# Paired query groups, one key projection, and two-bank maxima in a three-stage transformer block

### What is the reference?

```python
# x: (16, 256, 128)
def first_attention(x):              # 16 query heads, 4 key/value heads, head size 64
    h = dynamic_conv(x)              # 3-tap depthwise conv, gated per batch element
    q, k, v = h @ w_q.T, h @ w_k.T, h @ w_v.T        # k, v: each head serves 4 query heads
    scores = q k^T / 8, in 4 chunks of 64 keys       # softmax inside each chunk
    w = softmax(scores, axis=-1)
    out = sum_c(sum(w_c) * (w_c @ v_c)) / (sum_c sum(w_c) + 1e-9)
    return out @ w_o.T
x = layernorm(x + first_attention(x))
x_in = x
for l in range(2):                   # 8 heads of 64, window 64 with look-back, rotary, l2norm
    x = x + local_attention(shift_token(x), l) @ wo[l]
    x = x + gated_mlp(layernorm(shift_token(x)), l)
return layernorm(x_in + x)
```

### Which lines change?

The host no longer doubles each key head: the key weights are `w_k` transposed, and one projection of a batch element gives all four key heads, two neighbours side by side on the two halves of the partitions. The query weights are permuted so that the query heads of the same two neighbouring groups lie on the same halves. The scores of two steps (both groups of a pair) are issued together, alternating between the halves, and both now wait for the subtraction of the step before the pair. The PSUM banks are allocated as pairs, and VectorE's maxima and subtractions take two banks in one instruction, in the first attention and in the two layers.

```diff
-    pre = [("xT", 0), ("gate", 0), ("k", 0), ("q", 0), ("q", 1), ("k", 1), ("xT", 1)]
-    stride = {"xT": PAIR, "gate": PAIR, "k": 2 * PAIR, "q": 4 * PAIR, "v": PAIR, "o": A_STEPS, "out": A_SLOTS}
-    return SharedBanks(order, pre, stride, ("o", "out"), pre_places=[0, 1, -2, -1, 0, 1, -2])
+    pre = [("xT", 0), ("gate", 0), ("k", 0), ("q", 0), ("q", 1), ("xT", 1)]
+    stride = {"xT": PAIR, "gate": PAIR, "k": PAIR, "q": 4 * PAIR, "v": PAIR, "o": A_STEPS, "out": A_SLOTS}
+    return SharedBanks(order, pre, stride, ("o", "out"), pre_places=[0, 1, -2, -1, 0, 1])
...
-    2: ([("q", 4, 0, 1), ("q", 4, 1, 1)], [("k", 2, 0, 1)]),
-    3: ([("out", 1, 0, 0)], [("k", 2, 1, 1)]),
+    2: ([("q", 4, 0, 1), ("q", 4, 1, 1)], [("k", 1, 0, 1)]),
+    3: ([("out", 1, 0, 0)], []),
...
-        banks = [ctx.enter_context(nc.psum_tensor(f"bank{i}", [P, 512], FP32)) for i in range(8)]
+        bank_pairs = [ctx.enter_context(nc.psum_tensor(f"bank{i}", [P, 2, 512], FP32)) for i in range(4)]
+        banks = [bank_pairs[i // 2][:, i % 2, :] for i in range(8)]
...
-        wk = sb("wk", [P, A_KV, 2, A_HD])
+        wk = sb("wk", [P, A_KV // 2, 2 * A_HD])
...
-                    nc.scalar.activation(kT[pb][:, 2 * m:2 * m + 2, :], bank[:, :], ACT.Copy).then_inc(read[kind], 1)
+                    nc.scalar.activation(kT[pb][:, 0:A_KV // 2, :], bank[:, :], ACT.Copy).then_inc(read[kind], 1)
...
+            def score_pair(s):
+
+                return bank_pairs[s % 2][:, :, :].rearrange("p b n -> p (b n)").rearrange("p (h c k) -> p h c k", h=A_REP, c=CHUNKS)
+
             def maximum(n, s):
 
                 dve.wait_ge(scored, n + 1)
-                for k in range(2):
-                    nc.vector.tensor_reduce(mx[s % 2][:, 2 * k:2 * k + 2, :],
-                                            banks[2 * (s % 2) + k][:, :].rearrange("p (h c k) -> p h c k", h=2, c=CHUNKS),
-                                            AX.X, ALU.max).then_inc(max_set, 1)
+                nc.vector.tensor_reduce(mx[s % 2][:, :, :], score_pair(s), AX.X, ALU.max).then_inc(max_set, 1)
 
             def subtracted(n, s):
 
                 wait(dve, wT_made, 2 * (n - E_RING) + 2)
-                for k in range(2):
-                    dve.wait_ge(max_set, 2 * n + k + 1)
-                    ins = nc.vector.tensor_tensor(
-                        E[s % E_RING][:, 2 * k:2 * k + 2, :, :],
-                        banks[2 * (s % 2) + k][:, :].rearrange("p (h c k) -> p h c k", h=2, c=CHUNKS),
-                        mx[s % 2][:, 2 * k:2 * k + 2, :].unsqueeze(3).broadcast_to([P, 2, CHUNKS, CHUNK]), ALU.subtract)
-                ins.then_inc(sub_done, 1)
+                dve.wait_ge(max_set, n + 1)
+                nc.vector.tensor_tensor(E[s % E_RING][:, :, :, :], score_pair(s),
+                                        mx[s % 2][:, :, :].unsqueeze(3).broadcast_to([P, A_REP, CHUNKS, CHUNK]),
+                                        ALU.subtract).then_inc(sub_done, 1)
...
-                            both = [banks[k][:, :].rearrange("p (a k) -> p a k", a=4) for k in range(2)]
+                            both = bank_pairs[0][:, :, :].rearrange("p b (a k) -> p b a k", a=4)
                             dve.wait_ge(f_scored, n + 1)
-                            for k in range(2):
-                                nc.vector.tensor_reduce(m[:, k, :], both[k], AX.X, ALU.max).then_inc(f_max, 1)
+                            nc.vector.tensor_reduce(m[:, :, :], both, AX.X, ALU.max).then_inc(f_max, 1)
                             wait(dve, eT_made, 2 * (n - F_RING) + 2)
-                            for k in range(2):
-                                dve.wait_ge(f_max, 2 * n + k + 1)
-                                ins = nc.vector.tensor_tensor(e[:, k, :, :], both[k], m[:, k, :].unsqueeze(2).broadcast_to([P, 4, F_KEYS]), ALU.subtract)
-                            ins.then_inc(f_sub, 1)
+                            dve.wait_ge(f_max, n + 1)
+                            nc.vector.tensor_tensor(e, both, m[:, :, :].unsqueeze(3).broadcast_to([P, 2, 4, F_KEYS]),
+                                                    ALU.subtract).then_inc(f_sub, 1)
...
-                        ins = nc.tensor.matmul(dst, wk[:, 2 * m + k, :, :], hT[:, :], start=True, stop=True)
+                        ins = nc.tensor.matmul(dst, wk[:, k, :], hT[:, :], start=True, stop=True)
...
-                                                      e[:, 2 * hh + hp, 2 * kb:2 * kb + 2, :], ident[:, :])
+                                                      e[:, 2 * hp + hh, 2 * kb:2 * kb + 2, :], ident[:, :])
...
             def scores(i, s):
 
-                n, g = A_STEPS * i + s, s % A_KV
+                n, j = A_STEPS * i + s, s % A_KV // 2
                 p, tile = divmod(s // A_KV, TILES)
                 if tile == 0:
-                    pe.wait_ge(read["q"], 4 * (PAIR * i + p) + g + 1)
-                    if g % 2 == 0:
-                        pe.wait_ge(read["k"], 2 * (PAIR * i + p) + g // 2 + 1)
-                wait(pe, sub_done, n - 1)
-                for h in range(A_REP):
-                    lo = A_HD * (h % 2)
-                    ins = nc.tensor.matmul(
-                        banks[2 * (s % 2) + h % 2][:, SEQ * (h // 2):SEQ * (h // 2 + 1)],
-                        qT[p][lo:lo + A_HD, 2 * g + h // 2, P * tile:P * (tile + 1)],
-                        kT[p][lo:lo + A_HD, g, :], start=True, stop=True)
-                ins.then_inc(scored, 1)
+                    pe.wait_ge(read["q"], 4 * (PAIR * i + p) + 2 * j + 2)
+                    if j == 0:
+                        pe.wait_ge(read["k"], PAIR * i + p + 1)
+                wait(pe, sub_done, n)
+                for a in range(A_REP):
+                    for half in range(A_GROUP):
+                        lo = A_HD * half
+                        ins = nc.tensor.matmul(
+                            banks[2 * half + a // 2][:, SEQ * (a % 2):SEQ * (a % 2 + 1)],
+                            qT[p][lo:lo + A_HD, A_REP * j + a, P * tile:P * (tile + 1)],
+                            kT[p][lo:lo + A_HD, j, :], start=True, stop=True)
+                        if a == A_REP - 1:
+                            ins.then_inc(scored, 1)
...
                     if turn == "first" and s == 0:
                         scores(i, s)
-                        scores(i, s + 1)
                         pe.wait_ge(a_weights_in, 16 * N_A_WEIGHTS)
...
                     if exists(turn, s) and not (turn == "first" and s == 0):
                         scores(i, s)
-                        scores(i, s + 1)
...
-        "wqT": f["L0_attn_w_q"].T, "wkT": np.repeat(f["L0_attn_w_k"].reshape(A_KV, 1, A_HD, DIM), 2, axis=1).reshape(2 * A_KV * A_HD, DIM).T, "wvT": f["L0_attn_w_v"].T, "woT": f["L0_attn_w_o"].T,
+        "wqT": f["L0_attn_w_q"].reshape(A_KV // 2, 2, A_REP, A_HD, DIM).transpose(0, 2, 1, 3, 4).reshape(A_HEADS * A_HD, DIM).T, "wkT": f["L0_attn_w_k"].T, "wvT": f["L0_attn_w_v"].T, "woT": f["L0_attn_w_o"].T,
```

More of the change, by code:

```diff
@@ L463, in pre @@
                     sp.dma_start(dst, src).then_inc(gate_weights_in, 16)
-                for dst, src in ((wk[:, :, :, :].rearrange("p k a d -> p (k a d)"), t["wkT"]), (wq[:, :], t["wqT"])):
+                for dst, src in ((wk[:, :, :].rearrange("p a n -> p (a n)"), t["wkT"]), (wq[:, :], t["wqT"])):
                     sp.dma_start(dst, src).then_inc(qk_weights_in, 16)
```

### What does the profiler show before the change?

How to read it: one execution, slowest core, us unless ns; L and a number is a source line. 1 busy time by engine, 2 the same in 40 slices (tenths; PEclk the granted TensorE clock), 3 DMA queues, 4 the chain that set the end, 5 groups by cost and what they waited for, 6 DMA issues and landing times.

```text
span 1292.9 us, 37198 instructions
## 1 busy us (share of the span) xinstructions
PE 1199.1 (93%) x12352; PEld 982.1 (76%) x12352; DVE 1124.4 (87%) x2212; ACT 958.4 (74%) x1771; POOL 1069.6 (83%) x1429
## 2 busy tenths in 40 slices
PE   5899999999999999877899999999999999999985
PEld 4788888888888888765677777777777777777764
DVE  4999999999999999938888888888888989888873
ACT  4677777777777777646688888888887878787761
POOL 2689877777777777678999999999999999999961
PEclk9999999999999999989999999999999999999997
DMA  5100000000000000001112111111121111211110
GB/s 138 53 13 14 14 14 13 12 12 12 12 10 12 12 9 10 14 19 41 42 39 51 45 49 39 46 43 46 45 57 48 48 47 43 54 43 50 44 33 24
DMA packets 87054, 44.30 MB, mean 34 GB/s; under 512 B 43908, under 2 KB 80048, under 8 KB 86960
## 3 DMA queue, kind: packets, MB, share of 16 engines
q1 hardware_dynamic: 86960, 43.08, 13.1%
HBM read 19.99 MB, written 6.29 MB: 20 GB/s over the span
## 4 chain that ended last, share of the span: by engine, by line
POOL 47%; issue 19%; DVE 16%; PE 13%; POOLq 1%; ACT 1%; DVEq 0%; ACTq 0%
POOL rnorm L724 10%; POOL probs L661 10%; POOL kT L713 8%; POOL probs L774 4%; DVE sums L1100 3%; POOL kT L727 3%; DVE probs L1117 3%; DVE mx L1108 2%; PE bank L1559 2%; PE bank L1538 2%; PE bank L1594 2%; PE bank L1520 2%; POOL norm L721 1%; POOL rstd L672 1%; PE bank L1633 1%
## 5 line engine op out<-in xcount | busy, mean ns | idle before, releaser
L661 POOL TENSOR_TENSOR probs<-probs,coef 128x1024 f32<-128x1024 f32 x128 | 241.0, 1904 | 5.0
L724 POOL TENSOR_TENSOR rnorm<-norm,halves 128x8 f32<-128x8 f32 x128 | 213.8, 1671 | 10.7
L1108 DVE TENSOR_REDUCE mx<-bank 128x8 f32<-128x512 f32 x256 | 162.6, 677 | 9.4 <-PE bank L1419 9.4
L713 POOL TENSOR_TENSOR kT<-qT 128x512 f32<-128x512 f32 x128 | 164.0, 1281 | 7.2 <-DVE qT L1199 7.2
L1117 DVE TENSOR_TENSOR probs<-bank,mx 128x512 f32<-128x512 f32 x256 | 162.0, 674 | 0.4 <-issue 0.3
L861 ACT ACTIVATE probs<-probs 128x1024 f32<-128x1024 f32 x128 | 135.2, 1056 | 35.0 <-DVE probs L1117 33.1
L1100 DVE TENSOR_REDUCE sums<-probs 128x16 f32<-128x1024 f32 x128 | 153.9, 1211 | 2.1 <-ACT probs L861 2.0
L1404 PE MATMUL bank<-ident,probs 128*128 128x128 f32 x1024 | 137.8, 278 | 8.3 <-ACT wT L855 5.7
L727 POOL TENSOR_TENSOR kT<-kT,rnorm 128x512 f32<-128x512 f32 x128 | 133.6, 1044 | 10.0
L855 ACT ACTIVATE wT<-bank 128x512 f32<-128x512 f32 x256 | 137.3, 589 | 0.9 <-PE bank L1404 0.9
L1317 DVE TENSOR_REDUCE fmx<-bank 128x4 f32<-128x512 f32 x128 | 82.3, 685 | 59.8 <-PE bank L1594 59.8
(11 more groups left out here) (133 smaller groups left out, 3105.6 us busy)
## 6 DMA issues: line engine op xcount, KB each, us to landing
probs<-f_v SPq DMA_DIRECT2D x96, 128.0 KB, 2.3
res<-stage_x SPq DMA_DIRECT2D x48, 128.0 KB, 3.9
xn<-in_x SPq DMA_DIRECT2D x16, 128.0 KB, 2.2
xr<-in_x SPq DMA_DIRECT2D x16, 128.0 KB, 2.1
stage_x<-xo SPq DMA_DIRECT2D x32, 64.0 KB, 1.6
hn<-stage_x SPq DMA_DIRECT2D x32, 64.0 KB
mn<-mid SPq DMA_DIRECT2D x64, 32.0 KB
stage_x<-yo SPq DMA_DIRECT2D x16, 128.0 KB, 2.1
```

The lines of the kernel that those rows point to most:

```text
L661: nc.gpsimd.tensor_tensor(out=e[:, :, :, :], in0=e[:, :, :, :], in1=coef[r % 2][:, 2, A_REP * at:A_REP * (at + 1), :].unsqueeze(3).broadca ...
L713: nc.gpsimd.tensor_tensor(out=qk[m][:, :, :], in0=on_self[m % 2][:, :, :], in1=on_partner[m % 2][:, :, :], op=ALU.add).then_inc(added, 1)
L724: nc.gpsimd.tensor_tensor(out=rnorm[:, at], in0=norm2[:, 1, at], in1=halves[:, 0:F_HEADS], op=ALU.pow).then_inc(rnorm_set, 1)
L1108: nc.vector.tensor_reduce(mx[s % 2][:, 2 * k:2 * k + 2, :], banks[2 * (s % 2) + k][:, :].rearrange("p (h c k) -> p h c k", h=2, c=CHUNKS), ...
```

### What were the times without the change?

| | before |
|---|---|
| measured median of 3 | 1294.03 us |
| span of the profiled execution | 1292.9 us |
| TensorE matmul busy | 1199.1 us (93%) |
| VectorE busy | 1124.4 us (87%) |
| GpSimd busy | 1069.6 us (83%) |
| ScalarE busy | 958.4 us (74%) |
| chain that ended last | GpSimd 47%, issue 19%, VectorE 16%, TensorE 13% |

### What happened to the run time?

Change in run time: +0.45%.

The changed kernel takes 1299.45 us (median of 5, 1298.92 to 1301.19) against 1295.25 us for the kernel before in the same comparison (5 runs): a ratio of 1.0045, 95% interval 1.0034 to 1.0057. It is slower by 4.2 us by the medians and by about 5.8 us by the ratio, where 12 us faster was forecast.

The account below looks back on a forecast made before the run. The prediction took TensorE, with VectorE just behind, to bound the first attention and GpSimd to be fullest in the layers. About 10 us saved there plus 2 us in the layers gave 1294 - 12 = 1282 us, range 1269 to 1294.

Parts of the forecast that it names:

- As both engines bind, the smaller saving rules: about 10 us: First attention: TensorE and VectorE both nearly full, so of savings of 16.8 and 10 us only the smaller counts.
- strongest way to slower: First attention: pair's scores and first maximum wait longer; stalls 0.3 us per group beyond savings give 1313 us; slower 0.11.
- TensorE sets the pace with VectorE just behind: First attention: TensorE, 456.40 of 460 us busy, runs without gaps between groups; VectorE has 445.94 us.
- a key saving of 16.8 us: First attention, TensorE: half the key projection goes, 1.05 us per batch element, 16.8 us over sixteen.
- A net saving of 10 us on VectorE from merged operations: First attention: two-bank operations save 0.28 us per group, less 0.12 us lost; net 0.16 us, 10 us over 64 groups.
- The overlap that is lost: First attention, VectorE: a subtraction now waits for the whole maximum, estimated to lose 0.12 us once per group.
- 2 us in the layers: Layers: the same merge shortens a path that mostly waits elsewhere; 2 us allowed.

### Why was the prediction wrong?

**Main cause.** The change ties TensorE and VectorE closer together: the scores of a pair of steps start only after the step before it is subtracted, and the first maximum waits for nearly all 2.00 us of scores instead of the first half. These two waits alone, put into the kernel before, take it from 1293.44 to 1306.53 us, 13.1 us (ratio 1.0116). The halved key projection gives back 8 to 10 us of that: the changed kernel with the key work of before takes 1307.12 us (ratio 1.0119), the changed kernel 1299.45 us (ratio 1.0045). As 1306.53 and 1307.12 us agree, the rest of the change (the order of heads, the two-bank operations) adds nothing beside the two waits that these runs can tell apart. What is left over is the measured loss, 0.45% (1.0034 to 1.0057). In the profiled execution half of it lies in the first five groups, 3.6 us, and half in the rest of the first attention, 3.7 us.

**The step that failed: "As both engines bind, the smaller saving rules: about 10 us".** The sum took two engines that bind in turn as two separate budgets, and put the stall that pairing brings at nothing. The runs showed neither saving when it stood alone (1292.16 and 1293.36 us, below), and a price of 13.1 us for the two waits. They fit one loop in which each engine waits for the other. The stall of a tenth or two per group that the prediction set aside as its strongest way to slower is what happened: with only the waits added, the time from the fifth to the last group's sums grew from 489.65 to 500.82 us, 0.19 us for each of 59 groups. The price per group was seen; that the savings would not stand against it was not.

**"TensorE sets the pace with VectorE just behind" and so a key saving of 16.8 us: wrong for the kernel before.** TensorE showed 456.40 of 460 us busy, but that row counts modelled ends. With half of the key matmuls left out of the kernel before and nothing else changed, it took 1292.16 against 1293.44 us: a ratio of 0.9990 (0.9980 to 1.0000). TensorE's busy time fell to 450.73 us, and between 100 and 500 us its waits rose from 2.8 to 8.0 us, 3.4 of them for a small product of VectorE. The key work got its price only once pairing had delayed the scores: then it lies ahead of scores that VectorE waits for, 7.6 us between 100 and 500 us in the changed kernel with the key work of before and 2.3 us in the changed kernel. A saving that is worth about 1 us alone and 8 to 10 us beside another edit cannot be taken from a table of busy times.

**A net saving of 10 us on VectorE from merged operations, the term that the sum used: it measured nothing.** The merged maximum takes 1.21 us instead of 1.28 us, as forecast; the merged subtraction saves less, 1.23 us instead of 1.27 us. The overlap that is lost was charged once a group, 0.12 us, and that was too little. In the groups compared above, the first step's maximum starts 2.60 us ahead of the second's in both kernels, and the second's 2.45 us ahead of the sums instead of 2.39 us, so the wait between maximum and subtraction takes back all that the merged operations save. The merge alone, in the kernel before, gave 1293.36 against 1293.36 us, a ratio of 0.9999 (0.9988 to 1.0011), although VectorE's busy time fell by 8.6 us. With the maxima and subtractions of the first attention put back to one bank at a time, the changed kernel took 1297.54 us, a ratio of 1.0031 (1.0020 to 1.0042) against its own 1.0045: the merge may cost a little there, which these intervals leave open. The Trainium skill, VectorE: DVE Perf Modes, section Rules for kernel authors, advises for chained operations not to fuse them for speed, and to minimise their count rather than their semaphores. Read for this merge, the first half foretells no gain and the second half a gain from halving the count; the trace bears out the first half alone. Here two one-bank operations without a wait between them overlap (1.28 us for two of about 678 ns), and an operation that waits for the one before it starts 0.10 us after that one's end.

**The start was not in the sum at all.** The fifth group's sums end 3.6 us later than before: after longer idle stretches in the first groups (4.07 us instead of 3.60 us ahead of the value projection at 24 us, 2.22 us instead of 1.44 us ahead of the key projection at 33 us) TensorE was granted 0.50 of its clock from 42 to 48 us, where the kernel before had 1.00. The two waits alone, in the kernel before, make these stretches 4.06 and 2.31 us and the fifth group 3.0 us late. Fifty-two useless transposes in those stretches bring the changed kernel from 1299.45 to 1295.64 us. The Trainium skill, TensorE: Matmul & The Clock Gate, section What's actually happening, says that activity releases a throttle that is the default; the trace agrees: more idle time ahead of the scores, scores of 3.45 and 3.79 us, and 2.00 us each when the idle time was filled.

**2 us in the layers: not seen.** From the last group's sums to the end it took 743.4 us before and 742.6 us after, while kernels whose layers were left as before range from 739.5 to 743.4 us. GpSimd stayed the fullest engine there, 661.64 of 700 us.

What stays open: the two waits of pairing were added together, so the share of each is not known; and as one execution of each kernel was profiled, how much the start's loss differs from execution to execution is not known either.

### What carries over to other kernels?

Where two engines are both near full, find out which one pays by taking work off one alone, before adding up savings: here about half of the key projection, 16.8 us of TensorE work by the rows, was worth about 1 us, and 8.6 us less busy time on VectorE nothing. Merging the hand-overs between two such engines (one signal for two steps) can remove the slack that let them overlap, which cost 13.1 us here; count what each engine now waits for, from the start of the producer to the start of the consumer, in the group with the least slack. Look at the first groups separately: filling TensorE's idle time there with work that nobody reads was worth 3.8 us.

### What was not expected of the hardware?

TensorE's clock in the start differs between kernels that do nearly the same work there. In the kernel before with only the merged operations, whose TensorE work is unchanged, the granted clock from 37 to 42 and from 42 to 48 us was 0.61 and 0.76, and in the kernel before with half of the key work 0.54 and 0.81, against 1.00 in both stretches of the kernel before. The sums of their fifth group of steps were closed at 61.07 and 60.27 us against 59.80, with no measurable loss in the median. Whether the edit or the execution decides which stretches of the start run at 1.2 GHz is not shown: one execution of each was profiled, and the mean clock of the kernel before ranged from 0.982 to 0.991 between its own executions.

The second surprise is how exactly the losses match: two batch elements of the first attention take 67.94 us both with only the two waits added to the kernel before and in the changed kernel with the key work of before, although bank layout, order of heads and VectorE's operations all differ between the two.
